# Pair 1 normalised graph by graph, its degree from TensorE, and products apart from their spreads

### Which function is being tuned?

```python
h = relu(layernorm(x))                       # layer 0
deg = sum(adj, axis=-1)
agg = (adj @ h) / maximum(deg, 1e-6)
x = x + relu(concat([h, agg]) @ W.T)
h = relu(layernorm(x))                       # layer 1
q, k = split(h @ W_qk.T); v = h @ W_v.T
w = softmax(sum(q @ k.T / 8 * adj, axis=-1), axis=nodes)
x = x + w * v
h = relu(layernorm(x))                       # layer 2: three graph convolutions
h = relu(adj @ (h @ W1) + b1); h = relu(adj @ (h @ W2) + b2)
x = x + adj @ (h @ W3) + b3
h = relu(layernorm(x))                       # layer 3: diffusion over 3 hops
e = leaky_relu(sj[:, None, :] + si[:, :, None] + ab)
T = adj * exp(e); T = T / (sum(T, axis=-1) + 1e-12)
x = x + relu(sum over k of (T^k h) @ Wk[k] + bk[k])
```

### What does the change do?

Pair 1 of layer 0 is normalised graph by graph on VectorE, as pair 0 was, with the steps cut finer (statistics, moments, variance, factor, scale). Its degree is summed by TensorE from the transposed adjacency. Its own adjacency is therefore loaded last, and x and the transposed adjacency of pair 1 are loads of their own. The self part of `sage` and the hop products of layer 3 are TensorE steps apart from the spread that ends in the same bank. All five sequences are new, and the dummies are 9, 2 and 2 in place of 5, 5 and 12.

```diff
-FILL = {("turn_first", 1): 5, ("sage_y", 0): 5, ("turn0", 1): 12}
+FILL = {("turn_first", 1): 9, ("node_deg", 1): 2, ("sage_y", 0): 2, ("sage0", 0): 0}
+DEGREE_BY_TENSOR = (1,)
+FAST = 2
...
 TENSOR = """
-    turn_first/0.0 turn_first/1.1 sage_y/0.2 turn0/1.3 sage0/0.4 sage1/0.5 turn0/2.6 sage_y/1.7 sage_y/2.0 sage1/1.1
+    turn_first/0.4 turn_first/1.5 node_deg/1.0 sage_y/0.5 self1/0.3 turn0/1.6 self0/0.7 sage0/0 sage1/0 self0/1.5
+    turn0/2.1 sage_y/1.6 self1/1.7 sage_y/2.0 sage1/1 sage0/1 turn0/3.2 self0/2.1 self1/2.6 turn1/0.3 sage_y/3.4
...
 VECTOR = """
-    first_stats/0 degree/0 first_stats/1 degree_inv/0 first_scale/0 first_scale/1 turn_first/0 split_first/0
-    split_first/1 degree/1 turn_first/1 stats0/1 moments0/1 degree_inv/1 split/1 stats0/2 moments0/2 degree/2 sage_y/0
+    first_stats/0 degree/0 first_moments/0 first_var/0 degree_inv/0 first_factor/0 first_scale/0 first_stats/1
+    first_moments/1 first_var/1 split_first/0 turn_first/0 split_first/1 first_factor/1 first_scale/1 first_stats/2
+    first_stats/3 first_moments/2 first_var/2 first_moments/3 turn_first/1 degree_inv/1 first_factor/2 first_var/3
+    first_scale/2 split/1 stats0/2 first_factor/3 moments0/2 first_scale/3 degree/2 degree_inv/2 sage_y/0 turn0/1
...
+FREED_BY = {"self0": "sage0", "self1": "sage1", "hop_z": "diff_z", "hop_a": "diffuse0", "hop_b": "diffuse1"}
...
-            load_x_adj(1)
+            load_x(1)
+            load_adj_t(1)
             load_weight(1)
             load_x_adj(2)
-            load_adj_t(1)
+            load_adj_t(2)
             load_weight(2)
             load_x_adj(3)
-            load_adj_t(2)
             load_adj_t(3)
...
+            for j in DEGREE_BY_TENSOR:
+                load_adj(j)
...
+            def first_factor(n):
+                j, g = divmod(n, 2)
+                dve.wait_ge(got["first_rstd"], n + 1)
+                dve.wait_ge(got["deg_floor"], j + 1)
+                nc.vector.tensor_tensor(rstd_deg[j][:, g:g + 1], rstd[0][j][:, g:g + 1], deg_floor[j][:, g:g + 1],
                                         ALU.mult).then_inc(got["first_rstd_deg"], 1)
+
+            def scale_first(n):
+                j, g = divmod(n, 2)
+                dve.wait_ge(got["first_rstd_deg"], n + 1)
+                nc.vector.tensor_scalar(z[0][j][:, g, :], xs[j][:, g, :], mean_var[0][j][:, g, 0:1],
+                                        rstd_deg[j][:, g:g + 1], ALU.subtract, ALU.mult).then_inc(got["first_z"], 1)
...
+            def node_degrees(j):
+                free_bank("node_deg", j)
+                pe.wait_ge(adj_t_landed[j], DMA_INC)
+                v = view("node_deg", j, 2)
+                for g in range(2):
+                    last = nc.tensor.matmul(v[:, g:g + 1], adj_t_sb[j][:, g, :], minus_half[:, 0:1],
+                                            start=True, stop=True)
+                last.then_inc(mm["node_deg"], 1)
...
-            def project_and_spread(step, graphs_of_step, w, moved_ready):
+            def hop_product(step, graphs_of_step, w):
...
+            def hop_spread(step, product_step, graphs_of_step, moved_ready):
+
+                def do(j):
                     for r in moved_ready:
                         pe.wait_ge(r, j + 1)
+                    v = view(product_step, j, len(graphs_of_step), feat)
                     for i, g in enumerate(graphs_of_step):
                         last = product(v[:, i, :], pick(transT[j], g), pick(diff[j], g), start=False, stop=True)
                     last.then_inc(mm[step], 1)
                 return do
 
-            def sage(step, g):
+            def sage_self(step, g):
...
                     for c in range(fc):
                         product(v, pick(hT[0][j], g, c), pick(w_self, c), start=c == 0, stop=False)
+                return do
+
+            def sage(step, g):
+
+                def do(j):
                     pe.wait_ge(got["adjT_split"], j + 1)
                     pe.wait_ge(read["sage_y"], j + 1)
-                    product(v, pick(adjT_split[j], g), pick(sage_y[j], g), start=False).then_inc(mm[step], 1)
+                    product(view(f"self{g}", j, feat), pick(adjT_split[j], g), pick(sage_y[j], g),
+                            start=False).then_inc(mm[step], 1)
```

More of the change, by code:

```diff
@@ new lines @@
+    turn0/2.1 sage_y/1.6 self1/1.7 sage_y/2.0 sage1/1 sage0/1 turn0/3.2 self0/2.1 self1/2.6 turn1/0.3 sage_y/3.4
+    self0/3.5 sage0/2 sage1/2 qkv0/0.0 turn0/4.3 self1/3.4 qkv1/0.2 sage0/3 turn0/5.6 turn1/1.0 sage1/3 sage_y/4.2
+    adj_k/0.7 self0/4.6 qkv1/1.0 logit_row/0.3 qkv0/1.4 sage_y/5.7 adj_k/1.2 sage0/4 turn1/2.0 self1/4.2 self1/5.3
+    sage1/4 att_w/0.4 sage1/5 logit_row/1.7 prob_col/0.1 self0/5.2 turn0/6.1 turn1/3.0 qkv1/2.3 sage0/5 qkv0/2.6
+    sage_y/6.2 prob_col/1.1 turn0/7.5 self0/6.4 adj_k/2.1 qkv0/3.3 qkv1/3.2 near1/0.7 self1/6.0 turn1/4.5
@@ new lines @@
+    logit_row/2.6 sage0/6 sage1/6 hid1/0.2 adj_k/3.7 prob_col/2.4 sage_y/7.3 logit_row/3.0 qkv0/4.4 near2/0.5 qkv1/4.1
+    self0/7.2 self1/7.6 turn1/5.0 adj_k/4.7 near1/1.1 sage1/7 prob_col/3.5 hid2/0.4 qkv0/5.5 sage0/7 turn1/6.3
+    logit_row/4.0 qkv1/5.1 hid1/1.6 near1/2.7 supp3/0.4 adj_k/5.5 prob_col/4.6 near2/1.1 hid1/2.2 qkv1/6.3 hid2/1.1
+    gcn0/0.4 gcn1/0.6 qkv0/6.0 near1/3.3 adj_k/6.0 logit_row/5.7 supp3/1.2 near2/2.6 hid1/3.0 turn1/7.1 gcn1/1.7
+    logit_row/6.6 turn3/0.3 gcn0/1.4 hid2/2.0 qkv0/7.2 prob_col/5.5 diff_y1/0.6 prob_col/6.5 near2/3.7 near1/4.3
@@ new lines @@
+    supp3/2.1 qkv1/7.4 hid2/3.2 hid1/4.0 near1/5.5 gcn0/2.7 gcn1/2.0 turn3/1.4 diff_y0/0.1 adj_k/7.2 hid1/5.5
+    near2/4.3 supp3/3.4 logit_row/7.5 diff_y1/1.6 att_rows/0.2 near1/6.3 hid2/4.1 near2/5.5 gcn0/3.4 gcn1/3.7
+    trans/0.0 diff_y0/1.3 hop_z/0.7 hid1/6.0 supp3/4.1 prob_col/7.2 att_rows/1.0 diff_z/0 turn3/2.2 hid2/5.6 hop_b/0.1
+    near2/6.2 gcn0/4.3 diffuse1/0 diff_y1/2.0 diff_y0/2.4 gcn1/4.5 hop_a/0.2 trans/1.7 diffuse0/0 turn3/3.5
+    att_rows/2.3 supp3/5.6 near1/7.2 hid2/6.0 hop_z/1.3 hid1/7.7 diff_y1/3.1 diff_z/1 diff_y0/3.7 near2/7.2 hop_a/1.0
@@ new lines @@
+    supp3/6.3 diffuse0/1 hop_b/1.6 diffuse1/1 gcn1/5.0 att_rows/3.5 trans/2.1 turn3/4.4 gcn0/5.6 hop_z/2.7 diff_z/2
+    hop_b/2.6 gcn1/6.0 gcn0/6.2 hid2/7.1 diff_y0/4.3 diff_y1/4.0 hop_a/2.7 diffuse0/2 trans/3.2 att_rows/4.1
+    diffuse1/2 supp3/7.4 hop_z/3.7 turn3/5.5 hop_z/4.0 trans/4.1 diff_z/3 diff_y0/5.3 gcn0/7.5 gcn1/7.2 hop_b/3.4
+    hop_a/3.5 diff_z/4 diffuse1/3 turn3/6.7 diffuse0/3 diff_y1/5.1 hop_b/4.2 att_rows/5.4 diffuse1/4 hop_a/4.3
+    diffuse0/4 diff_y0/6.7 diff_y1/6.4 turn3/7.5 trans/5.6 att_rows/6.2 hop_z/5.3 diff_y1/7.0 diff_y0/7.1 diff_z/5
@@ L54 @@
+    att_rows/7.4 trans/6.7 hop_a/5.5 hop_z/6.6 diff_z/6 hop_b/5.2 diffuse0/5 diffuse1/5 trans/7.3 hop_z/7.0 diff_z/7
+    hop_a/6.4 diffuse0/6 hop_b/6.7 diffuse1/6 hop_a/7.2 diffuse0/7 hop_b/7.3 diffuse1/7
 """.split()
 SCALAR = """
-    turn_first/0 split_first/0 split_first/1 adj_hi/0 turn_first/1 split/1 sage_y/0 scale0/1 adj_hi/1 split/2 turn0/1
-    scale0/2 adj_hi/2 sage0/0 turn0/2 sage1/0 sage_y/1 scale0/3 sage_y/2 turn0/3 split/3 adj_hi/3 sage1/1 sage0/1
-    scale0/4 turn1/0 split/4 sage0/2 sage_y/3 sage1/2 turn0/4 qkv1/0 scale0/5 qkv0/0 turn0/5 sage1/3 sage0/3 split/5
@@ L59 @@
[L59 to L63, removed]
@@ L69 @@
[L69 to L73, removed]
+    split_first/0 turn_first/0 split_first/1 turn_first/1 split/1 adj_hi/0 adj_hi/1 sage_y/0 turn0/1 adj_hi/2 scale0/2
@@ new lines @@
+    sage0/0 sage1/0 turn0/2 split/2 sage_y/1 scale0/3 adj_hi/3 turn0/3 adj_hi/4 sage1/1 sage_y/2 sage0/1 turn1/0
+    scale0/4 sage_y/3 sage1/2 adj_hi/5 turn0/4 scale0/5 qkv0/0 qkv1/0 turn0/5 sage0/2 turn1/1 sage0/3 sage1/3 sage_y/4
+    qkv0/1 qkv1/1 adj_hi/6 sage_y/5 softmax/0 split/3 sage0/4 turn1/2 sage1/4 scale0/6 sage1/5 split/4 softmax/1
+    turn0/6 turn1/3 split_att/0 sage0/5 scale0/7 qkv0/2 qkv1/2 sage_y/6 adj_hi/7 split/5 scale2/0 turn0/7 qkv1/3
+    near1/0 qkv0/3 turn1/4 sage0/6 softmax/2 sage1/6 split/6 hid1/0 sage_y/7 scale2/1 qkv0/4 qkv1/4 softmax/3 near2/0
@@ new lines @@
+    turn1/5 near1/1 hid2/0 sage1/7 hid2_hi/0 qkv0/5 sage0/7 scale2/2 split/7 qkv1/5 softmax/4 turn1/6 near1/2 hid1/1
+    supp3/0 near2/1 scale2/3 qkv1/6 hid2/1 hid2_hi/1 qkv0/6 near1/3 hid1/2 softmax/5 split/8 supp3/1 near2/2 scale3/0
+    turn1/7 turn3/0 scale2/4 softmax/6 hid2/2 hid1/3 hid2_hi/2 near1/4 near2/3 qkv0/7 scale3/1 qkv1/7 diff_y1/0
+    supp3/2 scale2/5 hid2/3 hid2_hi/3 hid1/4 near1/5 turn3/1 diff_y0/0 scale2/6 near2/4 hid1/5 supp3/3 att_rows/0
+    exponent/0 near1/6 softmax/7 transition/0 trans/0 near2/5 hid2/4 hid2_hi/4 diff_y0/1 diff_y1/1 scale3/2 supp3/4
@@ new lines @@
+    hid1/6 turn3/2 att_rows/1 exponent/1 diff_z/0 hid2/5 near2/6 hid2_hi/5 scale3/3 transition/1 diff_y1/2 scale2/7
+    att_rows/2 exponent/2 near1/7 trans/1 turn3/3 hid2/6 diff_y0/2 hid2_hi/6 transition/2 supp3/5 hid1/7 diff_z/1
+    diff_y1/3 scale3/4 near2/7 diff_y0/3 att_rows/3 exponent/3 trans/2 turn3/4 supp3/6 diff_z/2 transition/3 hid2/7
```

(113 more changed lines are left out.)

87 lines of the change are left out of this document (24 added, 63 removed).

### What does the profiler show before the change?

The page is one execution under the profiler, slowest core; times in us unless marked ns, Lnnn a source line. Parts: engine busy times, 40 slices in busy tenths (PEclk is TensorE's granted clock), DMA queues, the critical chain, the costliest instruction groups (busy, mean ns, idle before and its releaser), DMA issues.

```text
span 184.1 us, 4286 instructions; the slowest of 8 cores (183.0 to 184.1 us)
## 1 busy us (share of the span) xinstructions
PE 175.5 (95%) x1412; PEld 173.3 (94%) x1412; DVE 142.0 (77%) x474; ACT 119.2 (65%) x284; POOL 89.8 (49%) x165
## 2 busy tenths in 40 slices
PE   6678999999999999999999999999999999999993
PEld 6568999999999999999999999999999999999992
DVE  2595699899999979897979899758636677748463
ACT  3248779679767385676486889669754565566620
POOL 2255679578279344220387093956200320996052
PEclk9997999999999999999999999999999999999998
DMA  6999993000000000000000000000100000014013
GB/s 149 252 249 336 353 211 113 0 4 0 0 4 0 5 0 0 2 0 4 0 0 5 0 4 0 0 4 0 59 4 0 2 5 0 0 61 171 0 59 116
DMA packets 5493, 9.98 MB, mean 54 GB/s; under 512 B 736, under 2 KB 2272, under 8 KB 5472
## 3 DMA queue, kind: packets, MB, share of 16 engines
q1 hardware_dynamic: 5184, 9.31, 16.4%
q10 hardware_dynamic: 288, 0.39, 0.8%
HBM read 7.61 MB, written 2.10 MB: 53 GB/s over the span
## 4 chain that ended last, share of the span: by engine, by line
PE 91%; DVE 3%; DMA 3%; POOL 1%; ACT 1%; issue 0%; SPq 0%; POOLq 0%; DVEq 0%
PE bank L924 24%; PE bank L926 24%; PE bank L925 24%; PE bank L1064 8%; PE bank L938 6%; DMA given<-in_packed_dram 3%; PE bank L1076 2%; PE bank L1120 1%; PE bank L1098 1%; ACT z_s L515 1%; PE bank L1089 1%; PE bank L1083 0%; PE bank L1109 0%; DVE hT_lo_s L704 0%; POOL rstd L380 0%
## 5 line engine op out<-in xcount | busy, mean ns | idle before, releaser
L374 POOL TENSOR_SCALAR var_eps<-mean_var 128x2 f32<-128x2 f32 x31 | 9.2, 296 | 59.5 <-DVE mean_var L679 58.5
L924 PE MATMUL bank<-w_hop_lo,hT_hi_s 128*128 128x256 f32 (+1 forms) x96 | 28.3, 295 | 0.0
L926 PE MATMUL bank<-w_hop_hi,hT_hi_s 128*128 128x256 f32 (+1 forms) x96 | 27.0, 281 | 0.0
L925 PE MATMUL bank<-w_hop_hi,hT_lo_s 128*128 128x256 f32 (+1 forms) x96 | 27.0, 281 | 0.0
L380 POOL TENSOR_TENSOR rstd<-var_eps,minus_half 128x2 f32<-128x2 f32 x31 | 22.8, 734 | 0.7
L671 DVE BATCH_NORM_STATS2 stats<-given 128x6 f32<-128x256 f32 x62 | 22.8, 410 | 0.1
L515 ACT ACTIVATE z_s<-given,shift,rstd 128x256 f32<-128x256 f32 x32 | 17.4, 594 | 6.4 <-POOL shift L394 6.4
L925 PEld LDWEIGHTS bank<-w_hop_hi,hT_lo_s 128*128 128x128 f32 x96 | 18.2, 190 | 0.0
L924 PEld LDWEIGHTS bank<-w_hop_lo,hT_hi_s 128*128 128x128 f32 x96 | 18.2, 189 | 0.0
L926 PEld LDWEIGHTS bank<-w_hop_hi,hT_hi_s 128*128 128x128 f32 x96 | 18.1, 189 | 0.0
L938 PE MATMUL bank<-ident,z_s 128*128 128x128 f32 x92 | 14.3, 279 | 1.9 <-ACT z_s L515 1.9
(11 more groups left out here) (166 smaller groups left out, 661.4 us busy)
## 6 DMA issues: line engine op xcount, KB each, us to landing
given<-in_packed_dram SPq DMA_DIRECT2D x4, 512.0 KB, 11.0
out_dram<-given SPq DMA_DIRECT2D x7, 256.0 KB, 2.1
given<-in_packed_dram SPq DMA_DIRECT2D x3, 384.0 KB, 8.3
z_s<-in_packed_dram SPq DMA_DIRECT2D x4, 256.0 KB, 12.0
given<-in_packed_dram SPq DMA_DIRECT2D x6, 128.0 KB, 6.5
hid_s<-in_packed_dram SPq DMA_DIRECT2D x2, 256.0 KB, 11.9
floored_s<-in_packed_dram SPq DMA_DIRECT2D x2, 256.0 KB, 12.6
qkv_s<-in_packed_dram SPq DMA_DIRECT2D x1, 384.0 KB, 9.6
```

What stands on the lines that cost most here:

```text
L924: nc.tensor.matmul(out_ap, lh, rl, start=start, stop=False, skip_group_check=True)
L925: nc.tensor.matmul(out_ap, ll, rh, start=False, stop=False, skip_group_check=True)
L926: return nc.tensor.matmul(out_ap, lh, rh, start=False, stop=stop, skip_group_check=True)
```

### How long did it take before?

| | before |
|---|---|
| median of 3 runs | 185.69 us |
| profiled execution, slowest core (core 4) | span 184.1 us, granted clock 0.988 |
| other cores of that execution | core 6: 183.0 us, clock 1.000; core 5: 183.8 us, clock 0.987 |
| TensorE matmul (PE) busy | 175.5 us, 95% |
| VectorE (DVE) busy | 142.0 us, 77% |
| ScalarE (ACT) busy | 119.2 us, 65% |
| GpSimd (POOL) busy | 89.8 us, 49% |
| chain that ended last | 91% PE, 3% DVE, 3% DMA |

### What was expected?

The prediction took TensorE, busy for 175.5 of 184.1 us, to bound the kernel. Its terms, 1.1 (head) + 0.4 (clock) - 0.1 (degree) - 0.1 (new sequences) = 1.3 us, gave 184.4 us, range 182.8 to 186.0.

### What happened to the run time?

The edit saved 1.6% of the run time.

The changed kernel takes 182.62 us (182.22 to 183.48, 4 runs) where the kernel before takes 185.72 (185.61 to 186.53, 4 runs): ratio 0.9836, 95% interval 0.9803 to 0.9870. The forecast was 184.4 us, and its range began at 182.8.

The account below looks back on a forecast made before the run.

Parts of the forecast that it names:

- TensorE sets the end, so only the head can move the time: Whole kernel: TensorE busy 175.5 of 184.1 us, no notable wait after 14.5 us; only the head or a new stall matters.
- Pair 1's second graph is ready at 14.0 us, 0.4 us sooner: Head: second graph's normalised rows at about 14.0 us, 0.4 us sooner, despite more VectorE work in front.
- The chain per graph on VectorE, without the GpSimd products, is what brings the rows: Head, pair 1: a chain per graph without GpSimd products, scaling on VectorE in 0.42 us a graph.
- Two matmuls for the degree cost 0.1 us: TensorE: the two added matmuls for the degree cost about 0.1 us at worst.
- The self part of pair 0 fills the gap, 0.7 us: TensorE's gap at the head takes six self matmuls of pair 0, 0.11 us each, 0.7 us together.
- The self part and the hop products apart from their spreads can hardly gain and may lose 0.1 us: New sequences: TensorE was already fed without a break, so splitting can lose by holding banks longer, 0.1 us against.
- The clock, 0.4 us: After the head's wait, 17 matmuls at clock 0.50 lose 1.1 us; a shorter, partly filled gap saves 0.4 us.
- the first term: Head: pair 1's second graph rows 0.4 us sooner; counted with 0.7 us of gap filling as 1.1 us together.

### Why the direction was right and the size too small

**The main cause: VectorE's order at the head.** The 3.1 us come from the first 22 us, mainly because VectorE gets to pair 1 two microseconds sooner. With VectorE's first entries put back in their old order and everything else of the change kept, the kernel took 185.54 us against 182.62 with the change and 185.85 for the kernel before in the same runs: 2.9 of 3.1 us gone. With those entries reordered in the kernel before, and one ScalarE entry moved, it took 184.30 us: 1.5 us gained by order alone. The rest of the change is worth 0.3 us without the new order (185.54 against 185.85) and 1.7 us on top of it, so the parts don't add. What makes the second half is shown only in part: with the new order and the gap filled, GpSimd still waited 1.00 us for VectorE's degree step of pair 2, and a weight split of 0.84 us stood ahead of that pair's scaling on ScalarE. The changed kernel has both the other way round; no run moved them alone. In the old order the scaling of pair 0's first graph stood behind an entry that waits for the second graph's load; in the new order it stands ahead of it, and pair 1's statistics stand ahead of the last remainder of pair 0. Where that load came without a wait, on two cores of the kernel with the old order put back, the core took 180.8 us, the top of what cores at full clock take after the change; the others took 182.1 to 184.3.

- **TensorE sets the end, so only the head can move the time: held.** Between 22 us and the end, 22 matmuls fewer took 2.60 us less, TensorE's usual 0.12 us each, so nothing was gained there.
- **Pair 1's second graph is ready at 14.0 us, 0.4 us sooner: the step that failed.** On the core I had read it was ready at 12.5 and the transposes began at 12.16 in place of 14.49, as they take the first graph while the second is being scaled; over the eight cores they began at 12.5 in the mean in place of 14.3, 1.8 us sooner. I added VectorE's entries ahead of the pair and started their sum at the old time. The order of the list moved that start itself: statistics at 8.18 us in place of 10.15. The scaling of pair 0's first graph at 7.12 us, whose row I quoted, stood behind a wait of 1.27 us for a load, and I didn't look for it.
- **The chain per graph on VectorE, without the GpSimd products, is what brings the rows: wrong.** With pair 1 normalised in the old way, in the new order, the kernel took 182.88 us, and its transposes began at 12.6 us in the mean: both as after the change.
- **Two matmuls for the degree cost 0.1 us: the wrong side of the account.** I priced what TensorE got (it was four instructions in the trace, 0.62 us long on one core, while VectorE was still making the input of its next products) and not what VectorE lost. With the degree summed by VectorE again and x and adjacency in one load, the kernel took 184.46 us, 1.8 us more. Of this 0.9 us is there at full clock, with the sum in VectorE's queue (0.41 us long) as a part of it that no run isolates; the rest is on slowest cores with a low clock, and why they had it is open.
- **The self part of pair 0 fills the gap, 0.7 us: it fills it, but the term doesn't stand alone.** In the changed kernel six self matmuls run ahead of pair 1's transposes. In the kernel before with the new order, filling the gap in the same way gave nothing (184.25 against 184.30 us), as TensorE then waited 0.77 us for pair 2's rows.
- **The self part and the hop products apart from their spreads can hardly gain and may lose 0.1 us: half right.** After 22 us they gained nothing against the kernel before. But the new sequences are built on them: with the self parts back beside their spreads the kernel took 187.47 us, with the hop products back 189.14 us.
- **The clock, 0.4 us: more like 0.8.** Cores at clock 1.000 went from 182.56 to 180.27 us in the mean, so 2.3 of the 3.1 us have nothing to do with it. The other 0.8 us is on the slowest core: before, cores with a low clock took 0.8 us more than the others and were the slowest in 21 of 25 executions; after the change one core of 32 had such a clock. The runs don't part this from the plain spread between cores.

So the direction was right, and of the sum the first term was 0.4 us where 1.8 us was measured. With 1.8 in its place the sum would be 2.7 us, at 183.0, and with 0.8 for the clock as well 3.1 us. That it then meets the measured gain is partly luck, as the parts taken singly don't add.

### What carries over to other kernels?

In an engine's fixed order, look for the first entry that waits for something late: all that stands behind it is late too, whatever it needs itself, and moving ready work ahead of it can be worth more than making the work cheaper. Add up a changed list from its first entry on, not from the old start of the part that changed. A filled gap only pays if the input after it comes sooner as well, so after one entry is moved, look along the lists for the next that is held. The price of one part of a tuned order, taken out alone, says what the order leans on and not what that part gained.

### What did the runs show of the hardware?

**What a low clock costs hangs on the next input that comes late.** In the kernel before with the new order seven of eight cores had a stretch at the low clock, and core 5 nearly none:

```profile
core 0: 182.0 us, clock 0.991
...
core 5: 181.9 us, clock 0.998
```

On core 0 the low clock (0.53 in the mean from 11 to 13 us) fell on real products and on the dummies, and pair 1's transposes began at 13.88 us, 0.81 later than on core 5:

```profile
12.28 1.77 PE L908 MATMUL bank<-ident 128*128 128x128 f32 x12
13.88 0.60 PE L938 MATMUL bank<-ident,z_s 128*128 128x128 f32 x4
...
16.51 0.66 PE L938 MATMUL bank<-ident,z_s 128*128 128x128 f32 x4
```

Pair 2's transposes began at 16.51 us on both cores, as ScalarE began to scale their rows at 15.36 us on one and at 15.37 on the other, and the spans differ by 0.1 us; all eight lie between 181.8 and 182.5. In the kernel before, the low clock of core 4 came later, between 15 and 19 us (17 matmuls in 3.00 us at 0.50), where no late input stood behind it, and the core took 1.1 us more than core 6, which had none. The Trainium skill's "TensorE: Matmul & The Clock Gate", section "What's actually happening", says that the clock knows only two levels, 1.2 and 2.4 GHz; the traces agree, as stretches that lie wholly inside a low one show a granted clock of 0.50 and those outside 1.00.

**The second of two 128 KB loads issued back to back lands at very different times on different cores.** In the run with VectorE's old order the statistics of the second graph, which wait for it, began at 5.85 us on core 4 and at 6.99 on core 5, though the first graph was ready at 3.66 and 3.22. On cores 0 and 7 they began without a wait at 4.72 and 4.52. As the slowest core is the metric, an order that doesn't wait for it narrows the cores too: 180.8 to 184.3 us in that run, 180.1 to 181.5 after the change.
